# Retention with decay on the values and attention queries straight from the retention output, in a decoder layer on eight cores

## The diff under test

The loads are put in another order: `first` holds all tokens and the q/k weights, `second` (256 KB) the v and gate weights, `mid` follows on the same queue, and only one small pack is on the other queue. The identity, the causal mask and other constants are made on the core, and the expert bias goes through two small transfers inside the core. The decay sits on the values (`v_decay`) and, by scale invariance, in the epsilon of the head norm (`rms_eps`), so scores take a 0/1 mask; the far block's scores are computed directly. The retention output is built by channels: squares are summed by matmuls with `sel`, the rates are spread back over channels by matmuls (`spread`), and no transpose follows. `Wo` is multiplied with a centring matrix and with the centred `w_q`, so raw queries come straight from the scaled output, ahead of the norm's rate; the rate is multiplied in by a diagonal matrix in the matmul that also transposes the queries (`query_T`). Each head has eight query channels and the negative maximum as the ninth, against a row of ones in `key_ext`. The softmax sums come from matmuls with blocks of ones. The experts' part is kept, apart from names and the bias.

```diff
--- before.py
+++ after.py
...
-WARM_UPS = 11
+WARM_UPS = 13
...
-    first=(("xT_0", P), ("w_qk", 2 * D)),
-    rope=(("cos", J * HALF), ("sin", J * RK), ("k_decay", RH), ("ident", P), ("w_v", VD)),
-    second=(("xT_1", P),),
-    masks=(("decay", RH * P),),
-    mid=(("ctxT", 2 * XK), ("w_x", 4 * D), ("w_g", VD), ("q_decay", P), ("head_mask", XH), ("block_mask", RH),
-         ("w_ret_o", 2 * D), ("norm_w", 1), ("iota_e", E)),
+    first=(("xT", T), ("w_qk", 2 * D)),
+    small=(("cos", J * HALF), ("sin", J * RK), ("v_decay", J * RH), ("rms_eps", J * RH), ("norm_w", 1), ("head_mask", XH),
+           ("slot_mask", 2), ("iota_e", E), ("bias", E)),
+    second=(("w_v", VD), ("w_g", VD)),
+    mid=(("w_ret_o", 2 * D), ("ctxT", 2 * XK), ("w_x", 4 * D)),
...
             sp.dma_start(part["first"][:, :], a["first"]).then_inc(s["first_loaded"], 16)
             sp.dma_start(part["second"][:, :], a["second"]).then_inc(s["second_loaded"], 16)
-            sp.dma_start(part["masks"][:, :], a["masks"]).then_inc(s["masks_loaded"], 16)
+            sp.dma_start(part["mid"][:, :], a["mid"]).then_inc(s["mid_loaded"], 16)
             sp.dma_start(part["ffn"][:, :], a["ffn"]).then_inc(s["ffn_loaded"], 16)
+            sp.wait_ge(s["bias_hi"], 1)
+            sp.dma_start(bias_r[0:1, :].bitcast(F32), bias_hi8[:, :].bitcast(F32)).then_inc(s["bias_hi_loaded"], 16)
+            sp.wait_ge(s["bias_lo"], 1)
+            sp.dma_start(bias_r[1:2, :].bitcast(F32), bias_lo8[:, :].bitcast(F32)).then_inc(s["bias_lo_loaded"], 16)
...
+                pool.wait_ge(s["v_kept"], j + 1)
+                pool.tensor_tensor(vd[:, j, :, :], v[:, j, :].rearrange("p (n c) -> p n c", c=RV),
+                                   v_decay[:, j, :].unsqueeze(2).broadcast_to([P, RH, RV]), ALU.mult).then_inc(s["v_decayed"], 1)
...
+                power(ssq[:, j, :], rms[:, j, :], s["rms_eps"], s["rms_rate"], j + 1)
...
+                power(ssq1[:, j:j + 1], rate1[:, j:j + 1], s["sum1_square"], s["rate1"], j + 1)
+                pool.wait_ge(s["rate1"], j + 1)
+                pool.tensor_tensor(diag1[:, j, :], wide_ident[:, :], rate1[:, j:j + 1].broadcast_to([P, P]), ALU.mult).then_inc(s["diag1"], 1)
...
-            act.dma_start(part["rope"][:, :], a["rope"]).then_inc(s["rope_loaded"], 16)
-            act.dma_start(part["mid"][:, :], a["mid"]).then_inc(s["mid_loaded"], 16)
-            act.dma_start(bias_in[:, :], a["bias"]).then_inc(s["bias_loaded"], 16)
-            act.preload_act_table_set("silu_and_others")
+            act.dma_start(part["small"][:, :], a["small"]).then_inc(s["small_loaded"], 16)
+            act.preload_act_table_set("exp_and_others")
...
+            def square(j):
+                act.wait_ge(s["ret_out"], j + 1)
+                act.activation(squares[:, j, :, :], o_ps(j), ACT.Square).then_inc(s["squares"], 1)
...
+            act.activation(probs1[:, 2:4, 0, :], bank[:, 2:4, P:2 * P], ACT.Copy).then_inc(s["far_kept"], 1)
+            act.activation(th[:, :, :], bank[:, G_BANK, :].rearrange("p (n t) -> p n t", n=2), ACT.Tanh, scale=0.5).then_inc(s["tanh"], 1)
...
+            raw_q_out(0)
+            sum1_out(0)
+            raw_q_out(1)
+            sum1_squared(0)
+            tok_q_out(0)
+            sum1_out(1)
+            tok_q_out(1)
+            sum1_squared(1)
+            act.wait_ge(s["queryT"], 2)
+            act.activation(queryT[:, 0, :, :], bank[:, QUERY_BANK[0][0], 0:2 * P].rearrange("p (a t) -> p a t", a=2), ACT.Copy).then_inc(s["queryT_kept"], 1)
+            act.wait_ge(s["x_scoresT"], 1)
+            act.activation(probsT[:, 0, :, :, :], bank[:, ST_BANK[0]:ST_BANK[0] + 4, 0:2 * P].rearrange("p b (a t) -> p b a t", a=2), ACT.Exp).then_inc(s["exp"], 1)
+            act.wait_ge(s["queryT"], 3)
+            act.activation(queryT[:, 1, 0, :], queryT_ps(1, 0), ACT.Copy).then_inc(s["queryT_kept"], 1)
+            act.wait_ge(s["x_scoresT"], 2)
+            for part_t in range(2):
+                c = COLS[1, part_t]
+                act.activation(probsT[:, 1, :, :, c], bank[:, ST_BANK[1]:ST_BANK[1] + 4, 0:2 * P].rearrange("p b (a t) -> p b a t", a=2)[:, :, :, c],
+                               ACT.Exp).then_inc(s["exp"], 1)
+            act.preload_act_table_set("silu_and_others")
...
+            dve.tensor_tensor(probs[:, :, :], bank[:, 0:4, 0:P], causal[:, 1:2, :].broadcast_to([P, RH, P]), ALU.mult).then_inc(s["decayed"], 1)
...
+                dve.tensor_tensor(ssq[:, j, :], ssq_ps(j), rms_eps[:, j, :], ALU.add).then_inc(s["rms_eps"], 1)
...
+                dve.tensor_tensor(og[:, j, :, :], u[:, j, :, :], rate_ps(j), ALU.mult).then_inc(s["scaled"], 1)
...
+            dve.tensor_tensor(key_ext[:, :, :, :], ext_ps.unsqueeze(2).broadcast_to([P, 2, 2, XK]),
+                              slot_mask.unsqueeze(1).unsqueeze(3).broadcast_to([P, 2, 2, XK]), ALU.mult).then_inc(s["ext_kept"], 1)
...
+                dve.tensor_reduce(tok_q[:, j, 8 * m:8 * m + 8, XD:XD + 1], bank[:, MAX_BANK[j] + m, :].rearrange("p (n k) -> p n k", k=XK),
                                   AX.X, ALU.max, negate=True).then_inc(s["max"], 1)
...
+            def attended(n, j, c):
+                o = COLS[j, c]
+                dve.wait_ge(s["sums"], n + 1)
+                dve.reciprocal(inv[:, j, o], bank[:, SUMS_BANK[j, c], o]).then_inc(s["inv"], 1)
+                dve.wait_ge(s["inv"], n + 1)
+                dve.wait_ge(s["av"], n + 1)
+                dve.tensor_tensor(att[:, j, o], bank[:, AV_BANK[j, c], o], inv[:, j, o], ALU.mult).then_inc(s["att"], 1)
...
+            pe.wait_ge(s["first_loaded"], 16)
+            for j in range(J):
+                mm(bank[:, QK_BANK[j], 0:2 * D], xT[:, tokens(j)], w_qk).then_inc(s["qk_proj"], 1)
...
+            pe.wait_ge(s["second_loaded"], 16)
             v_proj(0)
+            pe.wait_ge(s["ident_made"], 1)
             rot_T(0)
             v_proj(1)
+            pe.wait_ge(s["rotT_kept"], 1)
+            ret_scores(0, 0, 0, "far_scores")
             rot_T(1)
+            g_proj(0)
+            pe.wait_ge(s["decayed"], 1)
+            pe.wait_ge(s["rotT_kept"], 2)
+            for n in range(RH):
+                r = slice(RK * n, RK * n + RK)
+                mm(bank[:, n, P:2 * P], rotT[r, 0, 1, :], rotT[r, 1, 0, :], tile_position=(RK * n, 0))
+            ret_scores(1, 1, 2 * P, "near_scores")
...
+            mm(key_ps, w_xk, ctxT[:, 0:XK]).then_inc(s["key_proj"], 1)
+            mm(value_ps, ctxT, w_xv).then_inc(s["value_proj"], 1)
+            pe.wait_ge(s["centre_made"], 1)
+            mm(query_w_ps, centre, w_xq).then_inc(s["query_w"], 1)
...
+            def head_out(j, n, source, p, start, stop):
+                w = n % 2
+                return mm(bank[RV * w:RV * w + RV, O_BANK[j], n // 2 * P:(n // 2 + 1) * P], vd[:, source, n, :], p, start=start, stop=stop,
+                          tile_position=(0, RV * w), skip_group_check=True)
...
+            def square_sums(j):
+                pe.wait_ge(s["squares"], j + 1)
+                for n in range(2):
+                    last = mm(ssq_ps(j)[:, 2 * n:2 * n + 2], squares[:, j, n, :], sel[:, :], skip_group_check=True)
+                last.then_inc(s["square_sums"], 1)
+            def spread(j):
+                pe.wait_ge(s["rms_rate"], j + 1)
+                for n in range(RH):
+                    w = n % 2
+                    last = mm(rate_ps(j)[RV * w:RV * w + RV, n // 2, :], rms[:, j, n:n + 1].broadcast_to([P, RV]), ident[:, :],
+                              tile_position=(0, RV * w), skip_group_check=True)
+                last.then_inc(s["spread"], 1)
+            pe.wait_ge(s["sel_made"], 2)
+            square_sums(0)
+            pe.wait_ge(s["query_w_kept"], 1)
+            for n in range(2):
+                last = mm(bank[:, RET_W_BANK, n * T:(n + 1) * T], w_ret_o[:, n * P:(n + 1) * P], centred[:, :, :].rearrange("p a c -> p (a c)"), skip_group_check=True)
+            last.then_inc(s["ret_w"], 1)
...
+            def raw_query(j):
                 pe.wait_ge(s["scaled"], j + 1)
                 for n in range(2):
+                    last = mm(raw_q_ps(j), ret_w[:, n, D:], og[:, j, n, :], start=False, stop=n == 1, skip_group_check=True)
+                last.then_inc(s["raw_q"], 1)
+            def token_sums(j):
                 for n in range(2):
+                    last = mm(sum1_ps(j), og[:, j, n, :], ret_w[:, n, :], start=False, stop=n == 1, skip_group_check=True)
+                last.then_inc(s["sum1"], 1)
+            def x_scores(j):
+                pe.wait_ge(s["raw_q_kept"], j + 1)
+                for m in range(2):
+                    mm(bank[:, MAX_BANK[j] + m, :], raw_q[:, j, :], key_bd[:, 8 * m:8 * m + 8, :].rearrange("p n k -> p (n k)")).then_inc(s["x_scores"], 1)
+            pe.wait_ge(s["value_kept"], 2)
+            mm(raw_q_ps(0), query_w, xT[:, tokens(0)], stop=False, skip_group_check=True)
+            spread(0)
+            pe.wait_ge(s["gate"], 1)
```

(202 more changed lines are left out.)

557 lines of the change are left out of this document (200 added, 357 removed).

## The program it belongs to

```python
def attn(x):                                  # 4 heads, 32 channels of q/k, 64 of v
    q, k = rotary(x @ Wq.T), rotary(x @ Wk.T)
    decay_mask = where(t >= s, exp(log_decay[h] * (t - s)), 0)
    scores = (q * 32 ** -0.5) @ k.T * decay_mask
    o = scores @ (x @ Wv.T)
    o_n = o * rsqrt(mean(o * o) + 1e-5) * g_norm_w          # for each head
    return (o_n * silu(x @ Wg.T)) @ Wo.T

def xattn(x, ctx):                            # 16 heads of 8 channels, 64 keys
    q, k, v = x @ w_q.T, ctx @ w_k.T, ctx @ w_v.T
    return (softmax(q @ k.T * 8 ** -0.5) @ v) @ w_o.T

x = layernorm(x + attn(x))
x = layernorm(x + xattn(x, ctx))
x = layernorm(x + top2_of_8_experts(x))       # silu experts, mixed, then combined
```

## Where the time went without the edit

| what | before |
|---|---|
| time, median of 3 runs (lowest to highest) | 53.28 us (53.12 to 53.55) |
| span of the profiled execution, slowest core (core 6) | 52.6 us |
| spans of cores 0 to 7 in that execution | 48.5, 48.2, 48.5, 47.2, 47.8, 51.0, 52.6, 51.3 us |
| busy share on core 6: PE, VectorE (DVE), ScalarE (ACT), GpSimd (POOL) | 80%, 52%, 41%, 28% |
| bytes read from HBM by one core | 2.30 MB |
| share of the chain that ended last: PE, DMA, DVE, ACT | 63%, 14%, 7%, 4% |

### Its profile

One profiled execution on the slowest core, in us unless ns is written; L12 is line 12 of the kernel. 1 busy time (PEld: TensorE's weight loads), 2 busy tenths in 40 slices (PEclk: granted clock), 3 DMA queues, 4 the chain that ended last, 5 costly groups with the idle time before them and its releaser, 6 DMA issues.

```text
span 52.6 us, 740 instructions; the slowest of 8 cores (47.2 to 52.6 us)
## 1 busy us (share of the span) xinstructions
PE 42.2 (80%) x235; PEld 31.3 (60%) x235; DVE 27.2 (52%) x98; ACT 21.4 (41%) x59; POOL 14.7 (28%) x26
## 2 busy tenths in 40 slices
PE   2987005999999999999939999999998999989000
PEld 1742004756897798894615988576653988966000
DVE  0001600533803541168768999947383598982740
ACT  0360000024407090988438829720852099904000
POOL 5000400070093700074042996000070002900610
PEclk9999999999999999999999999999999999999997
DMA  0599799910000000000000000000000000000011
GB/s 0 137 326 174 202 286 263 300 60 0 0 0 0 0 0 0 0 0 0 0 6 0 12 0 6 0 0 0 0 0 0 0 0 0 12 0 0 0 47 53
DMA packets 1236, 2.48 MB, mean 47 GB/s; under 512 B 144, under 2 KB 784, under 8 KB 1232
## 3 DMA queue, kind: packets, MB, share of 16 engines
q10 hardware_dynamic: 368, 1.18, 8.5%
q1 hardware_dynamic: 864, 1.25, 8.2%
HBM read 2.30 MB, written 0.13 MB: 46 GB/s over the span
## 4 chain that ended last, share of the span: by engine, by line
PE 63%; DMA 14%; DVE 7%; ACT 4%; issue 3%; POOL 2%; POOLq 1%; SPq 1%
PE bank L666 56%; DMA second_pack<-second_dram 14%; POOL ln_rate L245 2%; ACT h_sb L391 2%; PE bank L690 2%; DVE ln_stats L424 2%; DVE acc L642 1%; PE bank L849 1%; PE bank L755 1%; ACT diag L412 1%; POOLq L67 1%; DVE x L440 1%; PE bank L853 1%; DVE og L499 1%; DVE y L440 1%
## 5 line engine op out<-in xcount | busy, mean ns | idle before, releaser
L245 POOL TENSOR_TENSOR ln_rate<-ln_var,minus_half 128x1 f32<-128x1 f32 x6 | 3.2, 544 | 11.8 <-DVE ln_var L435 11.8
L666 PE MATMUL bank<-warm 128*128 128x256 bf16 x25 | 4.6, 337 | 1.0 <-POOL warm L237 1.0
L448 DVE TENSOR_TENSOR by_cos<-bank,rope_pack 128x256 f32<-128x256 f32 x2 | 0.8, 425 | 8.7 <-PE bank L666 8.7
L304 ACT ACTIVATE rotT_sb<-bank 128x256 f32<-128x256 f32 x2 | 0.8, 384 | 8.3 <-PE bank L690 8.3
L666 PE MATMUL bank<-first_pack,second_pack 128*128 128x256 f32 x2 | 1.2, 715 | 3.6 <-DMA second_pack<-second_dram 3.6
L666 PEld LDWEIGHTS bank<-warm 128*128 128x128 bf16 x25 | 2.8, 120 | 2.0 <-POOL warm L237 1.0
L666 PE MATMUL bank<-ffn_r,x_r 128*128 128x512 f32 (+1 forms) x18 | 3.7, 353 | 0.3 <-ACT x_r L381 0.3
L666 PEld LDWEIGHTS bank<-v,ret_probs 128*128 128x128 f32 x16 | 3.8, 334 | 0.2
L473 DVE TENSOR_TENSOR ret_probs<-bank,masks_pack 128x128 f32<-128x128 f32 (+1 forms) x6 | 1.7, 329 | 4.0 <-PE bank L666 4.0
L666 PE MATMUL bank<-v,ret_probs 128*128 128x64 f32 x16 | 3.7, 414 | 0.0
L255 POOL TENSOR_TENSOR rot<-by_cos,by_sin 128x128 f32<-128x128 f32 x2 | 1.1, 562 | 8.8 <-DVE by_sin L450 8.8
(11 more groups left out here) (127 smaller groups left out, 98.6 us busy)
## 6 DMA issues: line engine op xcount, KB each, us to landing
mid_pack<-mid_dram ACTq DMA_DIRECT2D x1, 654.5 KB, 8.0
ffn_pack<-ffn_dram SPq DMA_DIRECT2D x1, 580.0 KB, 10.0
masks_pack<-masks_dram SPq DMA_DIRECT2D x1, 256.0 KB, 9.3
bias_in<-bias_dram ACTq DMA_DIRECT2D x1, 256.0 KB, 9.4
rope_pack<-rope_dram ACTq DMA_DIRECT2D x1, 242.0 KB, 3.2
first_pack<-first_dram SPq DMA_DIRECT2D x1, 192.0 KB, 2.9
out_dram<-y SPq DMA_DIRECT2D x2, 64.0 KB, 1.5
second_pack<-second_dram SPq DMA_DIRECT2D x1, 64.0 KB, 7.3
```

Source lines behind the costliest of these rows:

```text
L245: pool.tensor_tensor(rate, var_eps, minus_half[:, 0:var_eps.shape[-1]], ALU.pow).then_inc(done, 1)
L666: return pe.matmul(o, l, r, start=start, stop=stop, **k)
```

## On the chip

The edit saved 6.2% of the run time.

The changed kernel took 50.53 us (median of 4 runs, 50.11 to 52.51) against 53.41 us (53.12 to 53.99), a ratio of 0.938 with a 95% interval of 0.926 to 0.950. The medians in this document count every run; the ratio leaves out those in which the chip disturbed some cores.

The account below looks back on a forecast made before the run. The slowest core was taken to be set by TensorE's wait for `second` until 8.51 us and its half pace afterwards. 53.3 - 4.3 - 2.5 + 6 - 2.7 = 49.8 us, range 47.0 to 52.2.

Parts of the forecast that it names:

- Earlier start: Both q/k projections start with `first`, there by about 4.2 us instead of waiting for `second` at 8.51 us: gains 4.3 us.
- Earlier full pace: TensorE, with fewer and shorter pauses, at full pace earlier: 2.5 us gained of 4.1 us between cores 6 and 3.
- Added matmuls: Longer retention on TensorE: some 25 more small matmuls at about 0.25 us each, costing 6 us.
- Work that goes: First norm's chain, transposes, score weights and part of the split scores go: worth about 2.7 us.
- the two load terms: Earlier start (-4.3 us) and Earlier full pace (-2.5 us), both expected from starting the projections with `first`.
- The forecast slower case: Some core at half pace through mid-retention, half the added matmuls costing double, no pace gained: 55.3 us; slower by over 1%: 0.07.
- the tail behind the second norm: From the transpose at 40.13 us to the end of the 52.6 us span, 12.5 us stay unchanged.

## Review

### Why the prediction came out at the right time with two wrong terms

The main cause is the order of the loads, through TensorE's pace. Before, TensorE waited for the tokens of block 1 between its first two q/k projections, and three of the eight cores then ran at half pace to about 19 us or later. With the new loads and two more warm-ups alone the old computation took 49.79 and 50.63 us (before on the same chips 53.47 and 54.30 us), and the changed kernel took 50.53 and 50.37 us (before 53.41 and 54.30 us). With its loads undone the changed kernel took 54.43 us, of which some is a later loss of pace that followed no wait (two cores at half pace for 3.8 us, which made about 2 us of the span). Most of the gain is pace: the old kernel with only that pause filled, by 16 matmuls on zeros, took 50.95 us.

The prediction of 49.8 us, range 47.0 to 52.2, held the time of 50.53 us. It was a sum of four terms:

- Earlier start, -4.3 us. The place was right: the first pack landed 3.7 us after issue and both projections ran from 4.49 us on the slowest core. The size was wrong. The term was read off one core, the one whose tokens landed last (8.51 us); the other cores began their second projection at 5.7 to 8.0 us before. It also left out that the first projection, which was done during the wait, now runs ahead of the second: that one began at 8.55 us on the slowest core before and at about 5.5 us on the slowest core after, 3.0 us earlier. Beyond the filled pause the new loads gave 1.5 us on the middle core (47.55 to 46.0 us) and 1.2 us in time (50.95 to 49.79 us), not 4.3 us.
- Earlier full pace, -2.5 us. Right in kind and size: the filled pause alone gave 2.5 us (53.47 to 50.95 us). It also fits that single cores were late. Of 144 core spans of the kernel before 81 were at 50 us or more, with the filled pause 1 of 32, with the old computation under the new loads 1 of 80, with the changed kernel 6 of 80.
- Added matmuls, +6 us, counted as 25 of 0.25 us: far scores, eight value matmuls for block 1 in place of four and a state, spreads, square sums and wider projections. The total is near, but by other matmuls. Counted on core 1 of one profile of each computation under the new loads, from the start of each matmul to the start of the next and without waits, those listed come to about 2 us. The twelve value matmuls, eight of them for block 1, take 0.66 and 1.09 us in the changed kernel; the eight, the k/v state and its use that they replace took 1.06, 1.08, 0.70 and 0.65 us on core 3 before. Four spreads take 0.66 us, 0.17 us each. The price was taken from matmuls that hold 128 columns of weights and stream 64 columns, and the new ones hold 64 columns of weights, two heads side by side. About 4 us more are matmuls that weren't listed: the products of the weights with the centring matrix, the raw queries and their part from the tokens, and the padded keys with their row of ones.
- Work that goes, -2.7 us: the transposes, the score weights and part of the split scores. This was too small for TensorE. On core 1 the transposes and score weights alone took 2.7 us, and the scores after them take 2.4 us less. Of these 5.2 us, longer waits (2.7 against 2.3 us) and warm-ups (2.6 against 1.7 us) took back some. With the added matmuls the term makes +3.3 us. Measured with the loads the same it was +1.4 to +1.6 us up to the transpose of `x2` on core 1 (29.6 against 28.3 and 28.0 us), +0.9 us on the middle core, and nothing that can be told in time (50.37 against 50.63 us).

So the two load terms were forecast at 6.8 us together and gave 3.7 us (53.47 to 49.79, and 54.30 to 50.63), and the computation was forecast at +3.3 us and cost between 0 and 1.6 us. The errors nearly cancelled, so it is in part luck that the time came within 0.8 us of the forecast. The forecast slower case, half pace through the middle of the retention, came on no core of the first profile of the changed kernel, at 50.16 us. In its second, at 53.0 us, it came in part: on two cores the first four spreads took 1.12 us in place of 0.66, and four cores were at half pace in the experts. That the tail behind the second norm keeps its length (12.5 us before, 12.6 us after) was right in the first profile; on core 1 of the second it was 15.1 us.

What stays open is why just these cores changed pace late. Cores 5, 6 and 7 began their second projection at 7.05, 8.55 and 6.67 us and ran at half pace to about 19 us or later, while cores 0, 1 and 4, with 7.96, 7.65 and 7.69 us, were at full pace by 12.8 us. The landing alone doesn't decide it. Nor is it settled what makes a core fall back: eight cores in four profiles did so after a wait of 1.05 to 2.47 us, but no wait was put in on purpose to show it, and six cores in two profiles of the new computation did so without one.

### What to carry to other kernels

When the slowest of several cores sets the time, compare one and the same matmul form between the slowest and the fastest core before counting instructions: two thirds of what the new loads gave could be had from 16 matmuls on zeros in a pause (2.5 of 3.7 us). A load that held back TensorE cost more here than its wait, since the pace after it was lost too, so what the first matmuls need belongs in the first transfer with little beside it. Read a gain per core from the middle core as well as from the latest one, price a new matmul by its own shape, and list all that a change adds and takes away: here a right total of +6 us was made of the wrong matmuls.

### What was not expected of the hardware

- The granted clock in the profile read 1.00 on a core whose matmuls ran at half pace (core 6 before, 13.3 to 20.8 us), and 0.59 on another at half pace that had been at full pace earlier (core 3, 7.2 to 11.4 us). On one core, core 2, it read 1.00 and later 0.52 for the same half pace (5.7 to 9.5 and 12.9 to 16.2 us).
- The half pace lasted long: core 6 before had no gap longer than about half a microsecond from 8.55 us on and reached full pace only at about 20.8 us, 12 us later.
- The changed kernel fell to half pace with no wait of 0.2 us or more in the 7 us ahead of it (core 1 at 16.4 us in the profile at 53.0 us), and at the same place of the program on four cores in two profiles.
- The time of a run was 1.7 to 2.1 us above the span of its slowest core in nearly all runs of all kernels (50.16 against 48.2 us for the changed one), so spans and times are to be compared each with their own kind.
